# A graph network on one core: where the last layer adds its output bias and its skip rows

**Profiler page.** The page is one execution under the profiler, slowest core; times in us unless marked ns, Lnnn a source line. Parts: engine busy times, 40 slices in busy tenths (PEclk is TensorE's granted clock), DMA queues, the critical chain, the costliest instruction groups (busy, mean ns, idle before and its releaser), DMA issues. The chain is left out here.

```text
span 5457.6 us, 108793 instructions
## 1 busy us (share of the span) xinstructions
PE 5041.5 (92%) x24194; PEld 3588.1 (66%) x24194; DVE 4698.7 (86%) x14482; ACT 1975.4 (36%) x6836; POOL 1695.5 (31%) x1610
## 2 busy tenths in 40 slices
PE   4999799999899999989999979999999889999999
PEld 3777577777677777756666645555555557666666
DVE  7998699999899999968888867777777679999998
ACT  2565355555455555521111122222222222222222
POOL 0001444444254444445555400000000044344432
PEclk9999799999999999989999989999999989999999
DMA  4666455555445555457777745555555477777775
GB/s 133 208 220 202 128 158 157 158 157 158 134 145 158 157 157 158 154 166 241 241 241 241 226 152 182 172 181 174 178 177 176 157 245 250 247 247 251 251 249 181
DMA packets 927321, 1032.64 MB, mean 189 GB/s; under 512 B 77432, under 2 KB 844320, under 8 KB 927144
## 3 DMA queue, kind: packets, MB, share of 16 engines
q1 hardware_dynamic: 838376, 897.74, 50.7%
q0 software_dynamic: 88768, 133.02, 8.2%
HBM read 743.14 MB, written 418.35 MB: 213 GB/s over the span
## 5 line engine op out<-in xcount | busy, mean ns | idle before, releaser
L1085 POOL DMA_INDIRECT kept_rows<-table,gat_place x784 | 812.7, 1037 | 935.7 <-DVE gat_mean L1167 633.8
L1887 PE MATMUL qkv_product<-w_qkv,qkv_hidden_t 128*128 128x256 f32 (+1 forms) x3136 | 1081.1, 488 | 0.0
L1956 POOL DMA_INDIRECT kept_rows<-kv_table,dot_place x392 | 426.0, 1087 | 1846.7 <-DVE dot_place L2028 1255.0
L1282 PE MATMUL gat_p_next<-kept_w_gat,gat_mean_t 128*128 128x280 f32 x3136 | 881.6, 404 | 0.0
L1887 PEld LDWEIGHTS qkv_product<-w_qkv,qkv_hidden_t 128*128 128x128 f32 x3136 | 565.9, 190 | 232.0 <-issue 188.4
L1282 PEld LDWEIGHTS gat_p_next<-kept_w_gat,gat_mean_t 128*128 128x128 f32 x3136 | 577.8, 190 | 151.1 <-DVE gat_mean_t L1174 41.1
L1778 DVE TENSOR_TENSOR qkv_rows<-qkv_product,b_qkv_row 128x256 f32<-128x256 f32 (+1 forms) x784 | 399.9, 552 | 274.8 <-PE qkv_product L1887 272.0
L1421 POOL DMA_INDIRECT kept_rows<-table,gat_place x392 | 427.2, 1090 | 379.2 <-DVE gat_x_rows L1507 175.0
L1264 PE MATMUL gat_p_sum<-kept_rows,gat_onehot 128*128 128x264 f32 x1568 | 504.7, 404 | 20.0 <-DVE kept_rows L1151 3.1
L1347 ACT COPY gat_out_rows<-gat_p_next 128x264 f32<-128x264 f32 x784 | 296.5, 378 | 606.0 <-PE gat_p_next L1282 606.0
L1338 ACT ACTIVATE gat_mean_t<-gat_p_mean,kept_b_col 128x128 f32<-128x128 f32 x1568 | 494.3, 371 | 52.0 <-PE gat_p_mean L1273 45.5
(11 more groups left out here) (258 smaller groups left out, 9537.6 us busy)
## 6 DMA issues: line engine op xcount, KB each, us to landing
kept_rows<-table SPq DMA_DIRECT2D x168, 896.0 KB, 5.3
table<-gat_out_rows SPq DMA_DIRECT2D x112, 924.0 KB, 4.3
kv_table<-qkv_rows SPq DMA_DIRECT2D x56, 1792.0 KB, 9.4
table<-order_rows_out SPq DMA_DIRECT2D x56, 924.0 KB, 4.3
q_table<-qkv_rows SPq DMA_DIRECT2D x56, 924.0 KB, 4.3
dot_q_rows<-q_table SPq DMA_DIRECT2D x56, 924.0 KB, 9.0
x<-gat_x_rows SPq DMA_DIRECT2D x56, 896.0 KB, 5.0
dot_own_v<-kv_table SPq DMA_DIRECT2D x56, 896.0 KB, 9.8
```

Source lines behind the costliest of these rows:

```text
L1085: pool.indirect_dma_start(rows[:, a.s, b, 0, :], None, table_in, bass.IndirectOffsetOnAxis(place[:, a.s, b:b + 1], 0), bounds_check=N - 1, ...
L1282: last = nc.tensor.matmul(p_next[q][:, 0:WCOLS], mean_t[:, ring(a, b), c, :], k.w_gat[:, layer + 1, c, :], start=(c == 0), stop=(c == 1))
L1887: last = nc.tensor.matmul(product[m][out][:, 0:cols], hidden_t[:, r, c, :], w[:, c, :], start=(c == 0), stop=(c == 1))
L1956: pool.indirect_dma_start(rows[:, a.s, b, 0:KV], None, kv_table, bass.IndirectOffsetOnAxis(place[:, a.s, b:b + 1], 0), bounds_check=N - 1, ...
```

**Old kernel.**

| | us |
|---|---|
| time, median of 3 runs (5459.02 to 5469.26) | 5464.52 |
| the profiled execution's own time | 5459.3 |
| its span | 5457.6 |
| PE busy (92% of the span) | 5041.5 |
| DVE busy (86%) | 4698.7 |
| ACT busy (36%) | 1975.4 |
| POOL busy (31%) | 1695.5 |

**Reference program.**

```python
h = jnp.maximum(_layernorm(x, axis=-1), 0.0)
x = x + _L0_gnn_ref(h, src, dst, ...)          # x2 below
h = jnp.maximum(_layernorm(x, axis=-1), 0.0)
x = x + _L1_gnn_ref(h, src, dst, ...)

def _L1_gnn_ref(h, row, col, Wq, bq, Wk, bk, Wv, bv, Wo, bo):
    q, k, v = (h @ Wq.T + bq) * scaling, h @ Wk.T + bk, h @ Wv.T + bv    # as heads
    s = jnp.einsum('edh,edh->eh', q[row], k[col])
    attn = ...                                  # softmax of s over the edges of a row
    out = jax.ops.segment_sum(attn[:, None, :] * v[col], row, num_segments=N)
    return out.reshape(N, -1) @ Wo.T + bo
```

**Change tried.** POOL adds the output bias to the x2 rows while the projection has them in SBUF, and the sums are stored in a new table, `x2_more`. In the last layer the product loses its bias term, ACT copies it from PSUM to a ring of four SBUF buffers (`out_rows`), and POOL adds it to the rows read from `x2_more`. POOL's gathers of the batch four ahead are put in between these sums, one after each. The bias row is loaded with the qkv weights. Some semaphores of an earlier stage are shared from now on (not shown).

```diff
-def project(nc, k, tag, x, parts, er=None):
+def project(nc, k, tag, x, parts, more, x_more, er=None):
...
+        x_rows = k.rows[:, 0:2 * BATCH * F].rearrange("p (q b f) -> p q b f", q=2, b=BATCH)
+        added = s.sem("added")
+        more_stored = [s.sem(f"more_stored{i}") for i in range(2)]
...
                 sp.wait_ge(hid, a.i * BATCH)
+                sp.sem_inc(passed, 1)
+                sp.wait_ge(added, a.i + 1)
                 load_nodes(sp, x, xin[:, a.s], a.i, loaded[a.s], last and not padded)
...
+            def store_more(a):
+                sp.wait_ge(added, a.i + (RP + 1))
+                sp.dma_start(x_more[bass.ds(a.i * (BATCH * P), BATCH * P), :].rearrange("(b p) f -> p b f", p=P),
+                             x_rows[:, a.q]).then_inc(more_stored[a.q], 16)
+
             for h in range(RP):
                 load(batch_of(0, h))
             with sp.Fori(0, turns - 2) as turn:
                 for h in range(RP):
                     load(batch_of(turn, h + RP))
+                    store_more(batch_of(turn, h))
                     store(batch_of(turn, h))
             for h in range(2 * RP):
                 a = batch_of(turns - 2, h)
                 if h < RP:
                     load(a.plus(RP), h == RP - 1)
+                store_more(a)
                 store(a)
             for q in range(2):
+                sp.wait_ge(more_stored[q], 16 * (NBATCH // 2))
                 sp.wait_ge(stored[q], 16 * (NBATCH // 2) * len(parts))
+
+        @block.gpsimd
+        def _(pool):
+            def add_more(a):
+                pool.wait_ge(loaded[a.s], (a.round + 1) * 32)
+                pool.wait_ge(more_stored[a.q], a.pairs * 16)
+                pool.tensor_tensor(x_rows[:, a.q], xin[:, a.s], more.unsqueeze(1).to_broadcast([P, BATCH, F]),
+                                   ALU.add).then_inc(added, 1)
+
+            pool.sem_inc(added, RP)
+            with pool.Fori(0, turns) as turn:
+                for h in range(RP):
+                    add_more(batch_of(turn, h))
...
+        out_rows = s.sb("out_rows", [P, TURNS, F])
...
-            def gather(a):
-                pool.wait_ge(placed, a.i + 1)
+            def gather(a, b):
+                if b == 0:
+                    pool.wait_ge(placed, a.i + 1)
+
+                pool.wait_ge(averaged, a.n(b)[0] + 1)
+
+                pool.sem_inc(passed, 1)
+                pool.indirect_dma_start(rows[:, a.s, b, 0:KV], None, kv_table,
+                                        bass.IndirectOffsetOnAxis(place[:, a.s, b:b + 1], 0),
+                                        bounds_check=N - 1, oob_is_err=False).then_inc(gathered[a.s], 16)
+
+            def finish(a, b):
+                if b == 0:
+                    pool.wait_ge(x_loaded[a.q], (a.pairs + 1) * 16)
+                pool.wait_ge(taken, a.n(b)[0] + 1)
+                v = x_rows[:, a.q, b, :]
+                pool.tensor_tensor(v, v, out_rows[:, ring(a, b), :], ALU.add).then_inc(row_done, 1)
+
+            def first():
+                for h in range(RG):
+                    for b in range(BATCH):
+                        gather(Batch(0, h), b)
+
+            def batch(a, after):
                 for b in range(BATCH):
-
-                    pool.wait_ge(averaged, a.n(b)[0] + 1)
-
-                    pool.sem_inc(passed, 1)
-                    pool.indirect_dma_start(rows[:, a.s, b, 0:KV], None, kv_table,
-                                            bass.IndirectOffsetOnAxis(place[:, a.s, b:b + 1], 0),
-                                            bounds_check=N - 1, oob_is_err=False).then_inc(gathered[a.s], 16)
-
-            with pool.Fori(0, turns) as turn:
-                for h in range(RG):
-                    gather(Batch(turn, h))
+                    finish(a, b)
+                    if after >= RG:
+                        gather(a.plus(RG), b)
+
+            pool.sem_inc(row_done, TURNS - 1)
+            over_batches(pool, first, batch)
...
-                sp.wait_ge(row_done, (a.i + 1) * BATCH)
+                sp.wait_ge(row_done, (a.i + 1) * BATCH + (TURNS - 1))
...
-            def finish(a, b):
-                n, q = a.n(b)
-                dve.wait_ge(product, n + TURNS)
-                if b == 0:
-                    dve.wait_ge(x_loaded[a.q], (a.pairs + 1) * 16)
-                v = x_rows[:, a.q, b, :]
-                dve.tensor_tensor(v, p_next[:, 0:F], v, ALU.add).then_inc(row_done, 1)
 
...
-                    finish(a, b)
...
-                pe.wait_ge(row_done, n)
+                pe.wait_ge(taken, n)
                 for c in range(2):
-                    nc.tensor.matmul(p_next[:, 0:F], mean_t[:, ring(a, b), c, :], k.w_o[:, c, :], start=(c == 0), stop=False)
-                nc.tensor.matmul(p_next[:, 0:F], k.ones_b[0:3, :], k.bias_parts[:],
-                                 start=False, stop=True).then_inc(product, 1)
+                    last = nc.tensor.matmul(p_next[:, 0:F], mean_t[:, ring(a, b), c, :], k.w_o[:, c, :],
+                                            start=(c == 0), stop=(c == 1))
+                last.then_inc(product, 1)
...
+            def finish(a, b):
+                n, _ = a.n(b)
+                act.wait_ge(product, n + TURNS)
+                act.wait_ge(row_done, n)
+                nc.scalar.copy(out_rows[:, ring(a, b), :], p_next[:, 0:F]).then_inc(taken, 1)
+
...
                     ahead(copy_own, a.plus(2), b, 5, after - 2)
+                    finish(a, b)
...
+            load_qkv(nc, k, w_qkv, b_qkv, b_o)
             project(nc, k, "qkv", x2, [(q_table, QROW, k.w_qkv[:, :, 0:F], F, k.b_qkv_row[:, 0:F]),
-                                       (kv_table, 2 * F, k.w_qkv[:, :, F:3 * F], 2 * F, k.b_qkv_row[:, F:3 * F])])
+                                       (kv_table, 2 * F, k.w_qkv[:, :, F:3 * F], 2 * F, k.b_qkv_row[:, F:3 * F])],
+                    k.b_o_row[:], x2_more)
         if_crowded, k.pool_count = k.pool_count, if_fit
...
-            dot_layer(nc, k, by_src, q_table, kv_table, x2, out)
+            dot_layer(nc, k, by_src, q_table, kv_table, x2_more, out)
```

More of the change, by code:

```diff
@@ L244, in sort_and_project @@
         ready_there, there, ready_back, back = (s.sem(n) for n in ("ready_there", "there", "ready_back", "back"))
[L245 to L249, removed]
+        compared, rows_found, asked, passed = (s.sem(n) for n in ("compared", "rows_found", "asked", "passed"))
+        sorted_, dealt, dealt_turned, dealt_taken, flagged, flags_summed, walled = (s.sem(n) for n in (
+            "sorted", "dealt", "dealt_turned", "dealt_taken", "flagged", "flags_summed", "walled"))
+        fetched, listed, stored = k.pool_dma[0:3]
+        fetched_before, listed_before, stored_before = k.pool_count[0:3]
         block = ctx.enter_context(nc.Block())
@@ L315, in _ @@
                 pool.dma_start(graph.edges[2 * P:2 * P + 2, :], none[0:2, 0:P]).then_inc(listed, 16)
-            pool.wait_ge(listed, 64)
+            pool.wait_ge(listed, listed_before + 64)
             pool.wait_ge(asked, 1)
@@ L326, in _ @@
                                                 bounds_check=2 * P + 1, oob_is_err=False).then_inc(fetched, 16)
-            k.pool_count[0] += 16 * NG * BC * 2
+            for i, n in enumerate((16 * NG * BC * 2, 64, 64)):
+                k.pool_count[i] += n
             pool.wait_ge(walled, 1)
@@ L332, in _ @@
                 pool.dma_start(graph.walls[3 * P:NBK, :], both[0:NBK - 3 * P, g, 3, 0:WALL]).then_inc(stored, 16)
-            pool.wait_ge(stored, 64)
+            pool.wait_ge(stored, stored_before + 64)
         @block.vector
@@ L817, in _, with load_qkv @@
             dve.sem_inc(split, 1)
-def load_qkv(nc, k, w_qkv, b_qkv):
+def load_qkv(nc, k, w_qkv, b_qkv, b_o):
     with ExitStack() as ctx:
@@ L830, in _ @@
             sp.dma_start(k.b_qkv_row[:], b_qkv.rearrange("(o n) -> o n", o=1).to_broadcast([P, 3 * F])).then_inc(loaded, 16)
-            sp.wait_ge(loaded, 32)
+            sp.dma_start(k.b_o_row[:], b_o.rearrange("(o n) -> o n", o=1).to_broadcast([P, F])).then_inc(loaded, 16)
+            sp.wait_ge(loaded, 48)
 def load_nodes(sp, x, to, i, loaded, last):
@@ L1935, in dot_layer @@
              "mean_turned", "mean_copied", "product", "row_done", "passed"))
+        taken = s.sem("taken")
         gathered, before = k.pool_dma[0:RG], k.pool_count[0:RG]
@@ L2609, in gnn_kernel @@
         x2 = nc.dram_tensor("x2", (NP, F), F32, kind="Internal").ap()
+        x2_more = nc.dram_tensor("x2_more", (NP, F), F32, kind="Internal").ap()
         er_table = nc.dram_tensor("er_table", (NP, HEADS), F32, kind="Internal").ap()
@@ L2637, in gnn_kernel @@
             k.b_qkv_row = late.enter_context(nc.sbuf_tensor("b_qkv_row", [P, 3 * F], F32))
-            load_qkv(nc, k, w_qkv, b_qkv)
+            k.b_o_row = late.enter_context(nc.sbuf_tensor("b_o_row", [P, F], F32))
+            load_qkv(nc, k, w_qkv, b_qkv, b_o)
```

(5 more changed lines are left out.)

**Effect.**

| | before | changed |
|---|---|---|
| time, median of 4 runs, us | 5464.14 (5459.02 to 5469.26) | 5589.15 (5584.89 to 5592.93) |
| span of the profiled execution, us | 5457.6 | 5591.2 |
| projection: first to last start of its products, us | 1168.1 | 1332.4 |
| last layer: first to last start of its output products, us | 1032.6 | 998.5 |

A forecast was written before the change was run, and what follows sets the result against it. DVE and PE, nearly full together in the last layer, were taken to bound it, the smaller saving limiting the gain. The sum was 5464.5 - 109 + 30, about 5385 us, with a range of 5320 to 5450.

The forecast's parts named there:

- should cost little: Projection: POOL's adds and the extra store cost little, as PE is busy 1066 of 1150 us and DVE 844.
- The gain of the last layer: Last layer: DVE loses its closing sum, 129 us, PE its bias product, 109 us; the smaller bounds the gain, about 109 us.
- The loss beside POOL: Last layer: the weighing L2049, both inputs in SBUF, waits on POOL's adds, 0.08 us a block taken, 30 us in all.
- The way to slower that was named: Last layer: add with waits takes POOL 1.8 us, gather and add fill 2.9 us a block; kernel ends near 5540 us.
- a two-input add 1.96 times as slow as on DVE: POOL's add, by the skill's ratio, which no run then showed: an estimated 0.8 us in the last layer.

**Why the prediction was wrong.**

The forecast was 5385 us, 79 us faster than before; measured were 5589 us, 125 us slower.

The main cause is in the projection. The forecast said of it that POOL's adds and the extra store "should cost little" because DVE was busy only 844 of 1150 us there. This step failed, by 164 us. POOL's add of a batch is one instruction of 4.0 us that reads SBUF, and DVE's product of q and k rows, with both inputs in SBUF, had to wait for its end (1.74 us instead of 0.42 at the batch end looked at). The add came near the end of every batch, since it waited for the store of an earlier batch's sums. The statistics behind the product in DVE's order came late, ACT's root with them, PE stood idle 2.25 us instead of 0.95, and ran its next products at a granted clock of 0.62, 4.50 us for 2.83. Over the whole projection PE waited 86 us longer for ACT and took 74 us longer for the same work. With two fills in place of the add, so that POOL wrote for the same time but read nothing, the projection took 1172 us instead of 1332 and the kernel 5435.8 us. With the add left whole but started some 18 us ahead of the batch end, DVE still waited 101 us in all (133 in the changed kernel) and the projection took 1170 us, the kernel 5432.0 us. DVE's free time was real; what the forecast didn't ask is which of DVE's operations PE was waiting for at a batch end, where PE was already short.

The gain of the last layer was put at 109 us, the smaller of what DVE and PE lose. The runs fit this step but do not settle its size: with a fill that reads nothing in place of POOL's add, the layer took 95 us less than before, but in that kernel POOL's own work was shorter too (318 ns for 850).

The loss beside POOL was put at 30 us, for the weighing alone. For that operation it came out close (29 us more), partly by luck, as the value was picked from a range of 0.03 to 0.25 us a block. The term was too small because other DVE operations have both inputs in SBUF too: the larger of two logits took 974 ns for 199, 43 us in all, and all of them together grew by about 101 us. The layer gained 34 us instead of 79. With the fill in place of the add these operations had nearly their times of before (407 and 214 ns), and the layer took 61 us less than in the changed kernel; that all of the 61 us are the waits is likely and not shown, as POOL's work was shorter as well.

The Trainium skill, SBUF — State Buffer, "Who interferes with whom", states that a DVE instruction with two SBUF inputs contends with a GpSimd instruction that reads SBUF, not with one that only writes it. The traces agree on both: in the projection DVE's product took 425 ns beside fills and a mean of 764 beside adds. The forecast drew on it for the last layer only, and the projection has the same pair with a POOL instruction almost five times as long (4.0 us for 0.85).

The way to slower that was named, POOL's line of add and gather setting the pace of the last layer, did not come. The add took 0.85 us, not 1.8, and DVE waited 11.4 us for gathers, as before. The Trainium skill, GPSIMD Engine Reference, section 3.1, has a two-input add 1.96 times as slow as on DVE; the median add took 738 ns, 1.8 times DVE's 405 (the mean of 850, with its waits, is 2.1 times), so the trace is near it. It takes little to get there, though: with two fills and a wait in place of the add, POOL's line was 2.55 us a block, DVE waited 131 us for gathers, and the last layer took 47 us more than in the changed kernel.

**What to carry to other kernels.**

Before work is moved to POOL, list the DVE operations that read two inputs from SBUF in that stage: each can be held until the POOL instruction ends, so the length of one POOL instruction and the place where it starts matter more than POOL's share of busy time. Then look where the busiest engine is already short, here PE at the end of a batch, and keep POOL's reads away from the chain that ends there; one added wait that moved the add turned 125 us slower (5589 for 5464) into 29 us faster (5432 for 5461). Free time of an engine, summed over a stage, does not show the few microseconds on which another engine waits.

**What the runs showed of the hardware.**

- It is not always DVE that waits. At 4903.66 us POOL's add in the last layer began within 0.01 us of a DVE comparison that reads two SBUF inputs; DVE's took 1.08 us, as in the kernel before (a mean of 1082 ns), and POOL's add 1.66 us instead of 0.74:

```profile
4903.66 1.66 POOL L1995 TENSOR_TENSOR dot_x_rows<-dot_x_rows,dot_out_rows 128x256 f32<-128x256 f32 x1
4903.67 1.08 DVE L1026 TENSOR_TENSOR dot_onehot<-kept_iota,kept_local 128x896 f32<-128x896 f32 x1
```

- Scans with both inputs in SBUF are among the operations that grew in the last layer: the backward scan over the running maximum had a mean of 456 ns for 407, the backward scan over the sums 448 for 406. The four scans over the running maximum that began while an add ran took 0.93 to 0.94 us. The forward scan over the sums, also with both inputs in SBUF, stayed at 407 ns, and none of its 56 overlaps one of POOL's adds in the trace. The forward scan over the maximum, with one input in PSUM, stayed at 400 ns.
- The clock is a large part of the loss, but not in a fixed proportion. At the batch end shown, 1.67 of 2.97 us were the clock; over the projection it was under half (74.2 us of longer work against 85.9 us of longer waits). In the trace of the changed kernel PE's next eight products took 3.9 to 5.3 us behind 40 of the 54 batch ends that follow the first, and behind the other 14, after waits of 0.78 to 2.64 us, 2.83 us as before. So the length of the one wait alone does not tell which clock is granted behind it; what decides is not shown.
